# One more sorted tile and one fewer plain tile in each batch of a two-layer GNN kernel

**Trace summary.** The page is one execution under the profiler, slowest core; times in us unless marked ns, Lnnn a source line. Parts: engine busy times, 40 slices in busy tenths (PEclk is TensorE's granted clock), DMA queues, the critical chain, the costliest instruction groups (busy, mean ns, idle before and its releaser), DMA issues.

```text
span 2891.4 us, 64105 instructions
## 1 busy us (share of the span) xinstructions
PE 1666.1 (58%) x21347; PEld 1450.8 (50%) x21347; DVE 1693.7 (59%) x2674; ACT 743.5 (26%) x1745; POOL 2103.5 (73%) x2185
## 2 busy tenths in 40 slices
PE   4465655455544555446554456545657777776773
PEld 3355554354543555435454455434546666565662
DVE  7564545345543445434453354534469999999992
ACT  2321222122221222212221122212253332333320
POOL 5777777777777777777777777777626777777774
PEclk9876667767776777677676776766669999999995
DMA  8888877788868877688777887776639999899871
GB/s 268 245 254 228 243 228 214 210 238 235 239 196 217 245 227 233 194 227 241 229 226 201 231 241 229 215 208 156 178 91 243 234 225 222 213 223 213 218 174 47
DMA packets 695289, 621.70 MB, mean 215 GB/s; under 512 B 495876, under 2 KB 605432, under 8 KB 690736
## 3 DMA queue, kind: packets, MB, share of 16 engines
q1 hardware_dynamic: 604152, 403.49, 55.1%
q0 software_dynamic: 69440, 107.94, 12.6%
q10 hardware_dynamic: 21624, 109.32, 11.8%
HBM read 351.93 MB, written 268.62 MB: 215 GB/s over the span
## 4 chain that ended last, share of the span: by engine, by line
POOL 36%; PE 17%; issue 17%; DMA 12%; SPq 8%; DVE 7%; ACT 1%; POOLq 1%; DVEq 1%; ACTq 0%
POOL edge_store L767 26%; POOL gathered_rows L797 10%; SPq L504 7%; DMA side<-attr 5%; PE ps_p L1202 5%; PE ps_w L1266 4%; DVE arena L1666 3%; PE ps_p L1266 3%; DMA edge_store<-side,slot_idx 2%; DMA gathered_rows<-node_table_l,plain_slot 2%; PE ps_g L1249 2%; PE ps_g L1253 1%; DVE arena L1678 1%; PE ps_g L1250 1%; SPq L558 1%
## 5 line engine op out<-in xcount | busy, mean ns | idle before, releaser
L797 POOL DMA_INDIRECT gathered_rows<-node_table_l,plain_slot x1116 | 1062.1, 952 | 363.2 <-issue 321.4
L767 POOL DMA_INDIRECT edge_store<-side,slot_idx x1054 | 1033.6, 981 | 347.5 <-issue 331.7
L1202 PE MATMUL ps_p<-w_both,side 80*128 80x128 f32 x3228 | 561.9, 334 | 672.8 <-DMA side<-attr 602.9
L978 ACT ACTIVATE arena<-arena 128x512 f32<-128x512 f32 (+1 forms) x616 | 366.3, 595 | 1880.7 <-PE ps_w L1266 850.6
L1202 PEld LDWEIGHTS ps_p<-w_both,side 80*128 80x128 f32 x3228 | 497.1, 238 | 697.9 <-issue 555.0
L1666 DVE TENSOR_TENSOR arena<-ps_g,dst_rel 128x1024 f32<-128x1024 f32 (+1 forms) x238 | 262.1, 1101 | 721.0 <-PE ps_w L1266 717.0
L1266 PE MATMUL ps_w<-arena 128*64 128x128 f32 (+1 forms) x5708 | 409.8, 294 | 51.7 <-ACT arena L978 36.9
L1266 PEld LDWEIGHTS ps_w<-arena 128*64 128x64 f32 x5708 | 318.0, 159 | 96.7 <-DVE arena L1666 30.1
L1253 PE MATMUL ps_g<-tab,src_rest 125*128 125x64 bf16 x3876 | 198.1, 210 | 175.3 <-DVE src_rest L1651 173.2
L1266 PE MATMUL ps_p<-arena 128*64 128x128 f32 x3332 | 238.4, 288 | 91.4 <-DVE arena L1666 75.9
L1253 PEld LDWEIGHTS ps_g<-tab,src_rest 125*128 125x128 bf16 x3876 | 170.8, 109 | 216.6 <-DVE src_rest L1651 195.8
(11 more groups left out here) (139 smaller groups left out, 1755.1 us busy)
## 6 DMA issues: line engine op xcount, KB each, us to landing
edge_store<-zeros SPq DMA_DIRECT2D x34, 3300.0 KB
arena<-edge_store SPq DMA_DIRECT2D x34, 1650.0 KB, 11.1
side<-attr SPq DMA_DIRECT2D x172, 256.0 KB
arena<-edge_store SPq DMA_DIRECT2D x34, 1056.0 KB
src_rest<-mark_rows ACTq DMA_DIRECT2D x34, 832.0 KB
src_store<-src_rest SPq DMA_DIRECT2D x34, 832.0 KB, 5.0
arena<-edge_store SPq DMA_DIRECT2D x34, 594.0 KB
plain_store<-plain_e SPq DMA_DIRECT2D x35, 512.0 KB
```

What stands on the lines that cost most here:

```text
L767: pool.indirect_dma_start(out=store, in_=stage[:, c, i, :], in_offset=None, out_offset=bass.IndirectOffsetOnAxis(ap=slot_idx[:, s, t + i:t ...
L797: pool.indirect_dma_start(out=rows[s][:, i, :], out_offset=None, in_=table[layer], in_offset=bass.IndirectOffsetOnAxis(ap=plain_slot[:, s, ...
L978: act.activation(msg[:, slot, 0:nt, :], pre[:, slot, 0:nt, :], ACT.Relu).then_inc(d.relu_done, 1)
L1202: last = pe.matmul(ps_p[bank][:, i * P:(i + 1) * P], attr_buf[:, slot, e:e + P], w_both[:, :], start=True, stop=True)
```

**Timings so far.**

| what | value |
|---|---|
| time, median of 3 | 2895.52 us |
| the profiled execution, its span | 2893.22 us, 2891.4 us |
| GpSimd (POOL) busy | 2103.5 us, 73% |
| VectorE (DVE) busy | 1693.7 us, 59% |
| TensorE matmul (PE) busy | 1666.1 us, 58% |
| ScalarE (ACT) busy | 743.5 us, 26% |
| indirect gathers (POOL) | 1116, 952 ns each |
| indirect scatters (POOL) | 1054, 981 ns each |
| chain that ended last | POOL 36%, PE 17%, issue 17%, DMA 12% |

**Task.**

```python
def _L0_gnn_ref(x, edge_index, edge_attr, W_edge, b_edge, W1, b1, gamma, beta, W2, b2):
    src, dst = edge_index
    ea = edge_attr @ W_edge.T + b_edge                      # edge_attr: 206250 x 16
    msg = relu(x[src] + ea)
    h = (x + segment_sum(msg, dst, 6250)) @ W1.T + b1
    h = relu(gamma * (h - mean(h, 0)) * rsqrt(var(h, 0) + 1e-05) + beta)
    return h @ W2.T + b2

def _L1_gnn_ref(H, Xe, id_Xe, M_W, M_b, U_W, U_b):
    M_in = concatenate([H[id_Xe[0]], Xe], axis=1)           # Xe: 206250 x 64
    Z = segment_sum(relu(M_in @ M_W.T + M_b), id_Xe[1], 6250)
    return relu(concatenate([H, Z], axis=1) @ U_W.T + U_b)

h = maximum(_layernorm(x), 0); x = x + _L0_gnn_ref(h, edge_index, edge_attr_16, ...)
h = maximum(_layernorm(x), 0); x = x + _L1_gnn_ref(h, edge_attr_64, edge_index, ...)
```

**Change tried.** A batch of 47 tiles is split into 32 sorted and 15 plain ones. The sums of sorted groups are 132 columns wide. The ranking tree over the sorted tiles of a row had 32 places for 31 tiles, with one filler; now every place is a tile. The second unit of plain tiles has 7 tiles, not 8. The last batch keeps 14 plain tiles.

```diff
-BUCKET = 31
-PLAIN = 16
+BUCKET = 32
+PLAIN = 15
 BATCH = BUCKET + PLAIN
...
-WINDOW = 128
+WINDOW = 132
...
-assert all(nt % 2 == 0 for j, nt in UNITS + PLAIN_UNITS)
+assert all(nt % 2 == 0 for j, nt in UNITS) and all(nt > 2 for t, nt in PLAIN_UNITS) and BUCKET == 2 * LEVELS[0]
...
-        gathered_rows = sb("gathered_rows", [P, 2 * PLAIN * D])
+        gathered_rows = sb("gathered_rows", [P, (PLAIN + max(PLAIN, 2 * GROUP)) * D])
...
-        counted_cols = (BUCKET + 1) * RANK_COLS
+        counted_cols = BUCKET * RANK_COLS
...
-        col_loc = sb("col_loc", [P, BUCKET + 1])
+        col_loc = sb("col_loc", [P, BUCKET])
...
-                    load_attr(m, plain_at(m) + PLAIN_UNITS[q - NQ][0], UNIT, q % 2)
+                    load_attr(m, plain_at(m) + PLAIN_UNITS[q - NQ][0], PLAIN_UNITS[q - NQ][1], q % 2)
...
-                    blocks = (BUCKET + 1) // (2 * size)
+                    blocks = BUCKET // (2 * size)
...
-            dve.memset(col_loc[:, BUCKET:BUCKET + 1], -1.0).then_inc(counted_set, 1)
```

More of the change, by code:

```diff
@@ L1377, in _ @@
             pe.wait_ge(par_landed, 16)
-            pe.matmul(ps_w[:, 0:1], prm("iota", 1), prm("ones", 1)[:, 0:1], start=True, stop=True).then_inc(iota_turned, 1)
+            pe.matmul(ps_w[:, 0:1], prm("iota", 1)[:, 0:P], prm("ones", 1)[:, 0:1], start=True, stop=True).then_inc(iota_turned, 1)
             pe.wait_ge(consts_set, 6)
@@ L1587, in sum_columns @@
                 dve.wait_ge(col_matched, m + 1)
-                with nc.allow_low_precision(reason="counts of at most 31 tiles"):
+                with nc.allow_low_precision(reason="counts of at most 32 tiles"):
                     dve.tensor_reduce(col_sum[:, :], col_match[:, :, :].rearrange("p t j -> p j t"), AX_X, ALU.add).then_inc(col_summed, 1)
@@ L1787, in general @@
                                 dve.wait_ge(e.scattered, tiles + q * nt + (t + 1))
-                                dve.tensor_tensor(dst_match_g.rearrange("p (s w) -> p s w", w=P), iota.unsqueeze(1).broadcast_to([P, 4, P]),
+                                dve.tensor_tensor(dst_match_g.rearrange("p (s w) -> p s w", w=P), iota[:, 0:P].unsqueeze(1).broadcast_to([P, 4, P]),
                                                   parts[:, t, :].unsqueeze(2).broadcast_to([P, 4, P]), ALU.is_equal)\
@@ L1810, in _ @@
             dve.wait_ge(consts_set, 5)
-            dve.tensor_scalar(lower_b[:, :], prm("iota"), iota_p[:, 0:1], None, ALU.is_gt).then_inc(consts_set, 1)
+            dve.tensor_scalar(lower_b[:, :], prm("iota")[:, 0:P], iota_p[:, 0:1], None, ALU.is_gt).then_inc(consts_set, 1)
             dve.wait_ge(head_landed, 32)
-            dve.wait_ge(counted_set, 4)
+            dve.wait_ge(counted_set, 3)
             idx_batches = idx_all.rearrange("p (g t) -> p g t", t=BATCH)
```

**Estimate beforehand.** GpSimd's instruction stream was taken to bound layer 0, and three close limits (GpSimd, VectorE, DMA engines) layer 1 after the change. 2895.5 - 30 (layer 1) + 1 + 1 (layer 0) = 2867.5 us; predicted 2867 us, range 2855 to 2881.

**Effect.** The edit saved 1.5% of the run time.

The changed kernel takes 2851.70 us (median of 4, 2849.57 to 2859.42) beside 2895.28 us for the kernel before (4 runs): ratio 0.9854, interval [0.9833, 0.9875]: 43.6 us less by the medians, 42 us by the ratio. In a second comparison it took 2850.67 us beside 2893.76 us, ratio 0.9859 [0.9843, 0.9874], 43.1 us less. The forecast was 2867 us, a gain of 28 us, with a range of 2855 to 2881 us.

The account below looks back on a forecast made before the run.

Parts of the forecast that it names:

- The step that failed: Layer 1: three close limits of a turn do not overlap perfectly, so a turn of 19.1 us, 30 us gained over 33 turns.
- GpSimd's 18.8 us: Layer 1: GpSimd's need per turn with 15 gathers at 1.256 us each, where 16 made the turn of 20.0 us.
- VectorE's 18.95 us: Layer 1: floor of about 18.9 us, plus 0.24 us for the wider match, minus 0.18 us for the missing plain tile.
- VectorE's wait of 1.1 us a turn: Layer 1: VectorE waits for gathers 27.5 us in about 25 turns; taken off 20.0 us, this gave its floor of 18.9.
- the most there can be: Layer 1: GpSimd's stream alone would give 34 x 1.256 = 43 us gained.
- Layer 0: Bound by GpSimd's instruction stream, 47 DMAs kept: about 1 us for scatters replacing gathers, 1 us for the start.
- The three scatters more ahead of the first gather: Start of layer 0: three more scatters at 1.28 us each before the first gather; 0 to 4 us, counted as 1.
- The wider sums: Layer 0: on engines half idle; layer 1: 0.24 us a turn more on VectorE, against 0.18 us less for the missing plain tile.
- The way to the other side: DMA queues, 96% busy, hold layer 1 at 20 us; layer 0 pays scatters and wider sums: about 2903 us; slower, chance 0.03.

**Why the prediction was wrong, with the right mechanism.**

- **What the change gained.** The main cause is 34 gathers fewer in layer 1, where GpSimd's stream of indirect DMAs ends last: 0.95 us each and 0.30 us of issue, 1.256 us with the small waits. The changed kernel is 43.1 us faster in the comparison of five rounds (ratio 0.9859); the kernel before with those 34 gathers left out, and nothing else changed, is 42.3 us faster (0.9859 too). 34 x 1.256 is 42.7 us.
- **The step that failed** is the one where three limits of a turn of layer 1 (the work on one batch) were set beside each other, GpSimd's 18.8 us, VectorE's 18.95 us and one of the DMA engines: "The DMA engines, at 96% of 20 us, have a floor near 19.1 us". From it a turn of 19.1 us was taken, and a gain of 30 us. With 0.33 MB more to load in each turn the DMA engines' share rose to 0.99 and the time was the same, 2851.0 us; with 0.46 MB less it was 0.87 and the time again 2851.0 us. VectorE's measured turn after the change is 18.76 us. Without that floor the same sum, with VectorE's 18.95 us, gives 35 us gained and about 2863 us, still over 11 us too slow; the rest of the miss is in the next two points. The Trainium skill, Perfetto Trace Analysis, section Identifying the Most-Contended Engine, calls occupancy misleading for DMA because there are 16 engines, and asks for HBM utilization instead. The traces agree on the first half: shares of 0.87, 0.94 and 0.99, at 206, 230 and 250 GB/s, went with one and the same time.
- **The same step divided by the wrong turn.** The 96% came from 2250 to 2500 us, where most turns took 18.43 us and the mean was 19.2 us, not 20.0; 96% of that is 18.4 us, below the other two limits. VectorE's wait of 1.1 us a turn was an average over a stretch without waits and a later one with 1.6 us a turn (8.0 us, three waits of up to 2.9 us, in the 100 us from 2530 on). VectorE's floor before was 18.43 us, its turn where it did not wait, and 18.47 us in the mean with 34 gathers left out; the prediction had 18.9.
- **A stream is counted from end to end, not by the turn.** Before the change, VectorE's mean turn over the layer was 19.60 us, after it 18.76: 0.84 x 32 = 27 us. The other 14 us lie behind the last full turn: from the first plain sum of the 33rd batch to that of the 35th it took 32.2 us before (VectorE waiting for the last gathers) and 18.0 us after. A sum of turns misses this; first to last gather shows it, 710.3 against 669.6 us.
- **Why "the most there can be" was reached.** The prediction's upper limit of 43 us, GpSimd's stream alone, was right, and it is what was gained. The rest of the path stepped aside just far enough: GpSimd needs 15 x 1.256 = 18.84 us a turn, VectorE 18.76. One more gather a batch left out brings 3.4 us, narrower sums (130 and 64 columns for 132 and 72) alone 0, both together about 10. That the two came out level to 0.1 us was not forecast and is luck of this split.
- **Layer 0** was forecast to stay, 2 us slower. It stayed: 47 indirect DMAs a batch as before, and a mean end at 2090.8 us over eight profiles with the new split, 2090.9 over three with the old; their spread of 7 us would hide 2 us. That the stream is what binds there is shown by leaving out 32 gathers of it in the kernel before, 40 us less. The three scatters more ahead of the first gather do put it off, by 2.9 and 3.6 us in two profiles (it starts at 146.3 and 147.0, not 143.4 us), but the end of the layer does not show it.
- **The wider sums** were forecast to cost VectorE 0.06 us a turn net. Its usual turn went from 18.43 to 18.50 us, as forecast. In the old split 132 columns cost nothing (ratio 0.9993); in the new one 144 instead of 132 cost 24.7 us. What was not forecast is that ten of 32 turns are 0.84 us longer, with a wait of the 0/1 matrices for TensorE's sums (6.7 us in 600); that is 0.26 us a turn. Each of the ten begins at a lower granted clock of TensorE (last section).
- **The way to the other side**, layer 1 held at 20 us by the DMA queues while layer 0 pays, did not come: the DMA engines held nothing, and layer 0 paid nothing that shows.

**What to carry to other kernels.**

Where one engine's instruction stream runs without a gap through a stage, price the change by that stream from its first to its last instruction; then look, in windows of a few turns, at which engine is full before and after its lead is used up, and take floors only from windows of one regime. A high share of DMA time is a suspicion, not a floor: add bytes, and see whether the time moves. Once two engines are level, relieve both in one change, since each alone shows little (0 and 3.4 us alone, about 10 together).

**What the runs showed of the hardware that was not expected.**

The DMA engines took 21% more bytes a second (206 to 250 GB/s) in the same stage at a share of 0.87 to 0.99, with GpSimd's and VectorE's instructions no longer: the gathers took 952 and 951 ns in the mean, and VectorE was busy 293.1 and 292.5 of 300 us.

From 2200 to 2500 us the kernel with 128 columns and 15 gathers has a granted TensorE clock of 0.98; the changed kernel, with 132, has 0.95. Single turns of the changed kernel, its second profile (start:end, length, busy us and instructions of PE, PEld, DVE, ACT and POOL, granted PE clock, DMA share, GB/s):

```profile
2231.50:2250.00 18.50, 13.78 (x239) 11.49 (x236) 18.26 (x29) 6.06 (x14) 14.01 (x15) 1.00 0.94 233
2250.00:2268.50 18.50, 13.77 (x234) 11.49 (x232) 18.26 (x29) 6.06 (x14) 14.15 (x15) 0.99 0.96 235
2268.50:2287.80 19.30, 15.13 (x242) 12.80 (x240) 18.41 (x28) 6.01 (x14) 14.61 (x16) 0.93 0.90 223
2306.30:2325.70 19.40, 15.20 (x244) 12.85 (x242) 18.40 (x29) 6.12 (x14) 14.63 (x16) 0.93 0.90 223
```

In the long turns the clock was lower and TensorE busy 15.1 us, not 13.8. But the turn from 2213.0 to 2231.5 us, with a clock of 0.91, took 18.5 us. It matters where in the turn the clock falls. Stretches of 4 us at the start of a long turn, at the start of a usual one, and late in the turn with 0.91:

```profile
2268.00:2272.00 4.00, 4.00 (x52) 3.54 (x49) 3.35 (x7) 1.96 (x5) 3.08 (x4) 0.58 1.28 259
2231.50:2235.50 4.00, 3.85 (x79) 3.19 (x75) 3.96 (x8) 1.92 (x6) 3.09 (x4) 1.00 1.23 275
2222.00:2226.00 4.00, 2.81 (x30) 2.62 (x32) 3.97 (x6) 1.11 (x2) 3.08 (x4) 0.70 0.29 60
```

1.00 is the upper of the clock's two levels, 2.4 GHz; 0.58 means that most of the 4 us passed at the lower one, 1.2 GHz. In both profiles of the changed kernel each of the ten long turns has 0.57 to 0.62 in the 4 us around its first plain sum, where TensorE is busy all the time, and each of the other 22 has 1.00. Where the clock falls later, TensorE has time left (2.8 of 4 us busy), and VectorE loses nothing. That the low clock makes TensorE late by those 0.8 us fits all 64 turns, but no run sets the clock, and why it falls at the start of a turn more often with 132 columns than with 128 (with 128 columns and 15 gathers two of 32 turns begin so, and they are the two longest, 18.88 and 19.22 us) is open. In such short stretches the DMA share can be above 1 (1.28), so that there it is not a part of a whole.

A split of 33 and 14, which might relieve both engines in layer 1, needs another ranking tree and was not tried.
